# A lag of one step in the differential attention loop, and inverse roots by logarithm and exponential in both normed loops

## The chip, the cores and the metric

The kernel runs on one core of one Trainium2 chip. The metric is the device time of one execution in microseconds (us); less is better. A core has five engines with instruction queues of their own: TensorE (PE, its weight loads PEld), VectorE (DVE), ScalarE (ACT), GpSimd (POOL) and SyncE (SP, which issues the DMAs). They meet only at semaphores.

## The reference, cut to what matters

The model is a latent transformer of four layers. In each, 8 sequences of 64 tokens attend to a context of 8 x 1601 rows (cross-attention), then to themselves, then pass a feed-forward part. The cross-attentions differ in kind. Layer 0 norms each of 16 heads of 128 columns of the keys by its root mean square. Layers 1 and 3 have a mask. Layer 2 (called differential here, "dca" in the code) norms each head of 16 columns of the keys to mean 0 and variance 1, with a gain and a bias behind it, and treats the last 16 context rows apart. The part of the reference that the change touches is this, for every row of the context and every head:

```
layer 0:  k = k * rsqrt(mean(k*k over 128) + 1e-5) * gk
layer 2:  k = (k - mean(k)) * rsqrt(var(k over 16) + 1e-6) * w + b
p = softmax(q k / sqrt(d)) over the context;  out = p v
```

## The kernel before, in words

All four cross-attentions go through one function, `context_columns` (L352), which writes one software pipeline out as a flat list of steps and gives each engine its own copy of it. A step `i` is one tile of 128 context rows for 8 heads x 64 queries, so a score tile is 128 x 512. A group is the NT tiles of one sequence and one half of the heads; a batch is two groups (SPAN = 2 NT steps), and there are 8 batches. In the differential loop NT is 13 (the last tile has 49 rows), so SPAN is 26 and there are 208 steps behind a lead of 26. Each engine runs its step's operations in the order of its own block, and a delayed operation of tile i is simply written at step i + delay.

In a step of the differential loop the engines do this.
- PE: the score matmul of tile i into one of 3 banks (L512), after `maxed` of tile i - 3; the value matmuls of tile i - VAL (L525); in the first group of a batch the key and value projection of a tile of the next batch (L480), after the value copy and the bias add two tiles back; in the second group the turning of one pair of normed key tiles (L492). At a group's edge PE turns the 128 x 512 maxima (L544), spreads the reduced maximum (L553, into a single bank, so it also waits until the last tile of the group before has been subtracted), turns the sums (L562) and spreads the inverse sums (L570).
- ACT: at a group's edge the copy of the value sums (L620), the exponential of tile i - EXP (L629), the copy of the scores from the bank into `probs`, a ring of 20 tiles (L648), the copy of the projected values (L592), the square of the biased keys (L599), and the copy of turned keys with gain and bias (L607).
- DVE: the subtraction of the maximum for tile i - SUB (L710), the running maximum (L737; L735 for a group's first tile), which waits for ACT's copy of the same tile, the bias add of the projected keys (L673), and two steps later the sum of squares (L679). Once per batch it makes the mean square (L685) and, from ACT's square root (L633), the inverse root by a reciprocal (L690) and one Newton step of four operations (L691 to L694).
- POOL: adds the exponentials to a running sum (L810) and scales the keys by the inverse root (L795), two tiles a step.

SUB, EXP and VAL are NT + 3, NT + 4 and NT + 5. Counted from the step r = 0 that projects a batch's first tile, the roots fall at r = 14 (mean square), 15 (square root) and 16 (inverse), POOL's scaling at r = 17 to 23, turning and copying at r = 18 to 24, and the batch's first score at r = 26.

The loop of layer 0 (kind "rms") has the same frame; there PE projects the keys of the next batch for their squares alone (L466, squares L583, sums L664), and the inverse root scales the scores when they are copied.

ACT works with one set of function tables at a time; an instruction ACT_TABLE_LOAD stands in the trace wherever it changes from exponential to square root or back.

Of the kernel before, what the change touches and what calls it, by code (L numbers as in the profile page):

```python
# [8 lines left out]
ALU = mybir.AluOpType  # L9
# [342 lines left out]
def context_columns(nc, M, A, kind, scale, W, source):  # L352
# [9 lines left out]
    NI = NG * NT  # L362
    SUB, EXP, VAL = NT + 3, NT + 4, NT + 5
    RING, BANKS, KEYS = 20, 3, 3 if norm else 2
    V_BANKS, M_BANKS = ((3, 7), (5, 6)) if kind == "mask" else ((3,), (5,))
    T_BANK, X_BANK = 4, 6
    HALF = 2 * BANK
    LEAD = {"mask": 0, "rms": SPAN + 4, "dca": SPAN}[kind]
# [3 lines left out]
    with ExitStack() as ctx:  # L372
# [12 lines left out]
        if dca:  # L385
# [4 lines left out]
            rk, var, aid = (sb(n, [P, 1, NT, HEADS]) for n in ("rk", "key_var", "key_aid"))  # L390
        SLOTS = 3 if norm else 1
        with stage(nc, "ready", "scored", "by_act",
                   "by_dve", "maxed", "top_turned", "most_ready", "most_spread", "shifted", "exped", "valued", "summed",
                   "value_kept", "sum_turned", "sum_ready", "sum_clamped", "rest_ready", "rest_spread", "divided", "folded",
                   "projected", "squared", "reduced", "var_ready", "root_ready", "step", "scaled", "vals_kept", "keys_biased",
                   "keys_scaled", "keys_turned", "keys_kept") as (block, S):
# [60 lines left out]
            def _(pe):  # L457
# [38 lines left out]
                for i in STEPS:  # L496
                    if i == 0 and norm:
                        pe.wait_ge(S["squared"], LEAD)
                    if 0 <= i < NI:
                        g, s, t, lo, hi, m = at(i)  # L500
                        if i % SPAN == 0:
                            if dca:
                                pe.wait_ge(S["keys_kept"], len(PAIRS) * (s + 1))
                            else:
                                pe.wait_ge(keys_in[s % KEYS], 16 * (s // KEYS + 1))
                        if i >= BANKS:
                            if norm:
# [26 lines left out]
                    if key_tile(i, 0):  # L534
                        project_keys(*key_tile(i, 0))
                    if key_pair(i, NT + 5):
                        turn_keys(*key_pair(i, NT + 5))
                    g = due(i, NT)
                    if g is not None:
# [6 lines left out]
                        last.then_inc(S["top_turned"], 1)  # L546
                    g = due(i, NT + 2)
                    if g is not None:
# [29 lines left out]
            def _(act):  # L578
# [32 lines left out]
                if kind == "mask":  # L611
                    act.wait_ge(S["ready"], 1)
                for i in STEPS:
                    g = due(i, NT + VAL)
# [9 lines left out]
                    if 0 <= i - EXP < NI:  # L624
# [4 lines left out]
                        nc.scalar.activation(x, x, ACT.Exp, bias=bias, scale=scale).then_inc(S["exped"], 1)  # L629
                    s = key_stats(i, 3 if dca else 1)  # L630
                    if s is not None:
                        act.wait_ge(S["var_ready"], s + 1)
                        nc.scalar.sqrt(rk[:, s % SLOTS, :, :], var[:, s % SLOTS, :, :]).then_inc(S["root_ready"], 1)  # L633
                    if 0 <= i < NI and i % NT in BY_ACT:
# [14 lines left out]
                    if half_of(i):  # L649
                        square_half(*half_of(i))  # L650
                    if key_tile(i, 0):
                        keep_values(*key_tile(i, 0))
                    if key_tile(i, 1):
                        square_keys(*key_tile(i, 1))
                    if key_pair(i, NT + 5):
                        keep_keys(*key_pair(i, NT + 5))

            @block.vector
            def _(dve):
# [21 lines left out]

                def mean_square(s):
                    y, width, eps = var[:, s % SLOTS, :, :], (HD if norm else 16), (1e-5 if norm else 1e-6)
                    dve.wait_ge(S["reduced"], (SPAN if norm else NT) * (s + 1))
                    nc.vector.tensor_scalar(y, y, 1.0 / width, eps, ALU.mult, ALU.add).then_inc(S["var_ready"], 1)  # L685

                def inverse_root(s):
                    y, v, x = (z[:, s % SLOTS, :, :] for z in (rk, var, aid))
                    dve.wait_ge(S["root_ready"], s + 1)
                    step(nc.vector.reciprocal(y, y))  # L690
                    step(nc.vector.tensor_tensor(x, y, y, ALU.mult))  # L691
                    step(nc.vector.tensor_tensor(x, x, v, ALU.mult))
                    step(nc.vector.tensor_scalar(x, x, -0.5, 1.5, ALU.mult, ALU.add))
                    nc.vector.tensor_tensor(y, y, x, ALU.mult).then_inc(S["scaled"], 1)  # L694

                if kind == "mask":
                    dve.wait_ge(source.first_in, 16)
                    nc.vector.tensor_scalar(hidden[:, :, :], hidden8[:, :, :], -NEG, NEG, ALU.mult, ALU.add).then_inc(S["ready"], 1)
                    dve.wait_ge(S["ready"], 1)
                else:  # L700
                    nc.vector.memset(var[:, :, :, :], 1.0).then_inc(S["ready"], 1)
                    dve.wait_ge(S["ready"], 1)
                for i in STEPS:
                    if 0 <= i - SUB < NI:
# [5 lines left out]
                        nc.vector.tensor_tensor(x, x, M.bank[M_BANKS[g % len(M_BANKS)]][0:m, :], ALU.subtract).then_inc(S["shifted"], 1)  # L710
                    if 0 <= i < NI:
                        g, s, t, lo, hi, m = at(i)
                        x, bank, kept = top[0:m, g % 2, :], M.bank[i % BANKS][0:m, :], probs[0:m, i % RING, :]
                        if t not in BY_ACT:
                            dve.wait_ge(S["scored"], i + 1)
                            if i >= RING:
                                dve.wait_ge(S["valued"], i - RING + 1)
                                dve.wait_ge(S["summed"], i - RING + 1)
# [6 lines left out]
                        wait_kept(dve, i)  # L725
                        if t == 0 and g >= 2:
                            dve.wait_ge(S["top_turned"], g - 1)
                        if t > 0:
                            dve.wait_ge(S["maxed"], i)
                        if kind == "mask" and t == 0:  # L730
# [12 lines left out]
                    if key_tile(i, 2):  # L743
                        reduce_keys(*key_tile(i, 2))
                    s = key_stats(i, 2 if dca else 1)
                    if s is not None:
                        mean_square(s)
                    s = key_stats(i, 4 if dca else 2)
                    if s is not None:
                        inverse_root(s)  # L750
                    turned = M.bank[T_BANK].rearrange("p (b c) -> p b c", b=4)
                    g = due(i, NT + 1)
                    if g is not None:
# [35 lines left out]
            def _(pool):  # L789
# [8 lines left out]
                for i in STEPS:  # L798
                    if 0 <= i - VAL < NI:
                        j = i - VAL  # L800
                        g, s, t, lo, hi, m = at(j)
                        a, x = acc[0:m, g % 2, :], probs[0:m, j % RING, :]
                        pool.wait_ge(S["exped"], j + 1)
                        if t == 0:
                            if g >= 2:
                                pool.wait_ge(S["sum_turned"], g - 1)
                            nc.gpsimd.tensor_copy(a, x).then_inc(S["summed"], 1)  # L807
                        else:
                            pool.wait_ge(S["summed"], j)
                            nc.gpsimd.tensor_tensor(a, a, x, ALU.add).then_inc(S["summed"], 1)  # L810
                    if key_pair(i, NT + 4):
                        scale_keys(*key_pair(i, NT + 4))

# [2097 lines left out]
```

## Time and profile before

| | us |
|---|---|
| median of 3 runs | 3456.58 |
| lowest and highest run | 3451.17 and 3458.02 |
| the profiled execution, its own time | 3450.75 |
| its span, first to last instruction | 3449.0 |
| granted TensorE clock, mean over the span | 0.928 |

A span is cut into stretches by the times in the trace. The loop of layer 0 runs from 86 to 883 us, the differential loop from 2019 to 2583 us. A row of the timeline gives start, duration, engine, line, operation, and in square brackets how long the engine had sat idle and who released it. A matmul here is a float32 one, which stands as two passes ("x2"). The engines' durations overlap their neighbours' a little, so the distance between two starts is what an operation costs in a full queue.

### The profile page before, as it was taken

The page shows a single profiled execution, that of the slowest core. Times are in us where ns is not written, and L with a number is a line of the kernel's source. Part 1 is how long each engine was busy: PE and PEld are TensorE (multiplying, and loading weights), DVE is VectorE, ACT ScalarE, POOL GpSimd, SP SyncE. Part 2 cuts the span into 40 slices and gives each one's busy share as a digit, 9 for nine tenths or more (in the row PEclk, how much of TensorE's full clock was granted, in tenths as well). Part 3 has the DMA queues.
Part 4 walks back from the last instruction along what each step waited for, and adds up shares of the span by engine and source line. Part 5 has one row for each costly group of instructions (what it writes and reads, how often), then busy time and mean ns, then how long its engine had stood idle before and what let it go on. Part 6 is the DMA issues. An engine that isn't in the chain of part 4 may idle for free. (4 is left out here: it accounts for less than half of the span.)

```text
span 3449.0 us, 34408 instructions
## 1 busy us (share of the span) xinstructions
PE 2934.5 (85%) x10305; PEld 1458.9 (42%) x10306; DVE 2316.0 (67%) x3735; ACT 1689.9 (49%) x3381; POOL 1176.4 (34%) x992
## 2 busy tenths in 40 slices
PE   7999999998898989999942267888876699999897
PEld 3344444443555654444431132333334444444564
DVE  4688888889166537888567647777776368886143
ACT  2556665565243226666420236666652156665243
POOL 0023333336100004666533004655571036666002
PEclk9999999999899999999976579999987899999998
DMA  2100000000150011010010100000001211100401
GB/s 107 37 0 20 20 20 20 20 11 1 51 141 1 1 70 50 30 39 30 1 63 12 39 10 20 11 10 11 1 1 44 83 40 39 39 30 1 113 1 44
DMA packets 73481, 110.48 MB, mean 32 GB/s; under 512 B 15792, under 2 KB 61776, under 8 KB 71888
## 3 DMA queue, kind: packets, MB, share of 16 engines
q1 hardware_dynamic: 73296, 108.29, 9.7%
q8 instruction: 83, 1.36, 0.2%
q14 instruction: 102, 0.84, 0.1%
HBM read 107.23 MB, written 1.05 MB: 31 GB/s over the span
## 5 line engine op out<-in xcount | busy, mean ns | idle before, releaser
L810 POOL TENSOR_TENSOR acc<-acc,probs 128x512 f32<-128x512 f32 (+2 forms) x768 | 982.8, 1280 | 764.1 <-ACT probs L629 731.3
L529 PE MATMUL psum<-probs,ctx_rows 128*128 128x512 f32 (+1 forms) x1248 | 633.7, 594 | 17.4 <-ACT probs L629 7.7
L512 PE MATMUL psum<-QT,ctxT 128*128 128x512 f32 (+1 forms) x1248 | 634.1, 594 | 4.5 <-ACT ksq L583 2.7
L710 DVE TENSOR_TENSOR probs<-probs,psum 128x512 f32<-128x512 f32 (+2 forms) x832 | 558.3, 675 | 7.2 <-PE psum L553 7.0
L648 ACT COPY probs<-psum 128x512 f32<-128x512 f32 (+2 forms) x624 | 362.9, 582 | 204.6 <-PE psum L512 201.1
L466 PE MATMUL psum<-wk_sb,ctxT 128*128 128x512 f32 (+1 forms) x832 | 389.6, 596 | 10.5 <-ACT ksq L583 9.3
L529 PEld LDWEIGHTS psum<-probs,ctx_rows 128*128 128x128 f32 (+1 forms) x1248 | 233.8, 190 | 320.9 <-issue 283.6
L733 DVE SCALAR_TENSOR_TENSOR top<-psum,hidden,top 128x512 f32<-128x512 f32 (+1 forms) x384 | 287.5, 749 | 121.7 <-ACT probs L648 118.8
L583 ACT ACTIVATE ksq<-psum 128x1024 f32<-128x1024 f32 (+1 forms) x208 | 212.7, 1023 | 284.9 <-PE psum L466 277.3
L629 ACT ACTIVATE probs<-probs,hidden 128x512 f32<-128x512 f32 (+1 forms) x416 | 299.0, 723 | 56.7 <-DVE probs L710 54.7
L807 POOL COPY acc<-probs 128x512 f32<-128x512 f32 x64 | 39.2, 613 | 840.6 <-ACT probs L629 840.6
L512 PEld LDWEIGHTS psum<-QT,ctxT 128*128 128x128 f32 (+1 forms) x1248 | 216.7, 186 | 226.0 <-issue 206.8
L629 ACT ACTIVATE probs<-probs 128x512 f32<-128x512 f32 (+2 forms) x416 | 259.8, 627 | 57.6 <-DVE probs L710 57.0
L664 DVE TENSOR_REDUCE key_var<-ksq 128x8 f32<-128x1024 f32 (+1 forms) x208 | 251.7, 1211 | 16.2 <-ACT ksq L583 16.2
L466 PEld LDWEIGHTS psum<-wk_sb,ctxT 128*128 128x128 f32 (+1 forms) x832 | 153.0, 186 | 221.5 <-issue 164.1
L512 PE MATMUL psum<-QT,keysT 128*128 128x512 f32 (+1 forms) x416 | 230.9, 639 | 1.2 <-ACT keysT L607 1.2
L737 DVE TENSOR_TENSOR top<-probs,top 128x512 f32<-128x512 f32 x192 | 145.0, 755 | 94.0 <-ACT probs L644 89.5
L737 DVE TENSOR_TENSOR top<-psum,top 128x512 f32<-128x512 f32 x192 | 132.2, 688 | 105.1 <-ACT probs L648 104.6
L795 POOL TENSOR_TENSOR kn<-kn,rk 128x256 f32<-128x256 f32 (+1 forms) x104 | 62.7, 625 | 266.4 <-DVE rk L694 266.4
L480 PE MATMUL psum<-wkv,ctxT 128*128 128x512 f32 (+1 forms) x208 | 115.7, 643 | 5.6 <-ACT vals L592 3.7
L644 ACT ACTIVATE probs<-psum,rk 128x64 f32<-128x64 f32 x512 | 111.4, 335 | 0.8 <-PE psum L512 0.8
L525 PEld LDWEIGHTS psum<-probs,vals 128*32 128x32 f32 (+1 forms) x1664 | 34.0, 111 | 182.2 <-issue 82.9
(440 smaller groups left out, 3910.7 us busy)
## 6 DMA issues: line engine op xcount, KB each, us to landing
ctx_rows<-in_ctx_rows SPq DMA_DIRECT2D x24, 832.0 KB, 4.5
ctxT<-in_ctx_T SPq DMA_DIRECT2D x24, 800.5 KB, 5.2
ctxT<-in_ctx_T SPq DMA_DIRECT2D x8, 792.5 KB, 4.4
wq_sb<-in_L_xattn_Wq SPq DMA_DIRECT2D x3, 2048.0 KB, 7.5
wo_sb<-in_L_xattn_Wo SPq DMA_DIRECT2D x3, 2048.0 KB, 9.4
wd<-in_L_ffn_wd SPq DMA_DIRECT2D x1, 3072.0 KB, 11.7
w_q<-in_L_attn_w_aq SPq DMA_DIRECT2D x8, 256.0 KB, 3.1
w_o<-in_L_attn_w_ao SPq DMA_DIRECT2D x1, 2048.0 KB, 10.3
```

The lines of the kernel that those rows point to most:

```text
L466: last = nc.tensor.matmul(M.bank[bank + j][0:hi - lo, :], ctxT[:, s % KEYS, lo:hi], wk[:, half * HALF + j * BANK:half * HALF + (j + 1) * B ...
L480: nc.tensor.matmul(M.bank[X_BANK + t % 2][0:hi - lo, :], ctxT[:, s % KEYS, lo:hi], wkv[:, :], start=True, stop=True).then_inc(S["projected ...
L512: nc.tensor.matmul(M.bank[i % BANKS][0:m, :], key, M.QT[:, s, HG * (g % U):HG * (g % U + 1), :], start=True, stop=True).then_inc(S["scored ...
L529: last = nc.tensor.matmul(M.bank[V_BANKS[g % len(V_BANKS)]], rows[0:m, s % 2, t, :], probs[0:m, j % RING, :], start=t == 0, stop=t == NT - 1)
L583: nc.scalar.square(ksq[0:hi - lo, v % 2, :], flat[0:hi - lo, bank * BANK:bank * BANK + HALF]).then_inc(S["squared"], 1)
L629: nc.scalar.activation(x, x, ACT.Exp, bias=bias, scale=scale).then_inc(S["exped"], 1)
L648: nc.scalar.copy(probs[0:m, i % RING, :], M.bank[i % BANKS][0:m, :]).then_inc(S["by_act"], 1)
L664: nc.vector.tensor_reduce(var[0:hi - lo, s % SLOTS, t, HG * half:HG * (half + 1)], ksq[0:hi - lo, v % 2, :].rearrange("p (h d) -> p h d", ...
L710: nc.vector.tensor_tensor(x, x, M.bank[M_BANKS[g % len(M_BANKS)]][0:m, :], ALU.subtract).then_inc(S["shifted"], 1)
L733: last = nc.vector.scalar_tensor_tensor(x, bank, hidden[0:m, s, t:t + 1], x, ALU.add, ALU.max)
L737: last = nc.vector.tensor_tensor(x, kept if norm else bank, x, ALU.max)
L810: nc.gpsimd.tensor_tensor(a, a, x, ALU.add).then_inc(S["summed"], 1)
```

## The change

In the differential loop a constant LAG of 1 is added. DVE takes the running maximum of tile i - 1 at step i instead of that of tile i, and all that follows from the maximum (its turning, its spread, SUB, EXP, VAL) moves one step. ACT copies the projected values one step later, and the turned keys one step later. The score matmul of the first group of a batch waits for the pair of turned keys that it reads, not for all seven.

In both normed loops the mean square, the square root and the reciprocal are replaced: ACT computes the logarithm of (sum / width + eps) and then the exponential of -0.5 times it, DVE makes one Newton step from it with four operations. A table set that holds both functions is named at the start of ACT's block. In the differential loop the roots move one step earlier: logarithm and exponential at r = 14, Newton at r = 15.

```diff
-    SUB, EXP, VAL = NT + 3, NT + 4, NT + 5
+    LAG = 1 if dca else 0
+    SUB, EXP, VAL = NT + 3 + LAG, NT + 4 + LAG, NT + 5 + LAG
...
-    HALF = 2 * BANK
+    HALF, TURN = 2 * BANK, NT + 5
...
-                        if i % SPAN == 0:
-                            if dca:
-                                pe.wait_ge(S["keys_kept"], len(PAIRS) * (s + 1))
-                            else:
-                                pe.wait_ge(keys_in[s % KEYS], 16 * (s // KEYS + 1))
+                        if dca and i % SPAN < NT:
+                            pe.wait_ge(S["keys_kept"], len(PAIRS) * s + t // 2 + 1)
+                        if i % SPAN == 0 and not dca:
+                            pe.wait_ge(keys_in[s % KEYS], 16 * (s // KEYS + 1))
...
-                    g = due(i, NT)
+                    g = due(i, NT + LAG)
...
-                    g = due(i, NT + 2)
+                    g = due(i, NT + LAG + 2)
...
+                else:
+                    nc.scalar.preload_act_table_set("natural_log_exp_and_others")
+                    act.wait_ge(S["ready"], 2)
...
-                    s = key_stats(i, 3 if dca else 1)
+                    s = key_stats(i, 2 if dca else 1)
                     if s is not None:
-                        act.wait_ge(S["var_ready"], s + 1)
-                        nc.scalar.sqrt(rk[:, s % SLOTS, :, :], var[:, s % SLOTS, :, :]).then_inc(S["root_ready"], 1)
+                        y = rk[:, s % SLOTS, :, :]
+                        act.wait_ge(S["reduced"], (SPAN if norm else NT) * (s + 1))
+                        if s >= SLOTS:
+                            act.wait_ge(S["keys_scaled"] if dca else S["by_dve"], (NT if dca else U * (NT - len(BY_ACT))) * (s - SLOTS + 1))
+                        nc.scalar.activation(y, var[:, s % SLOTS, :, :], ACT.Ln, bias=tiny[:, 0:1], scale=1.0 / WIDTH).then_inc(S["logged"], 1)
+                        act.wait_ge(S["logged"], s + 1)
+                        nc.scalar.activation(y, y, ACT.Exp, bias=0.0, scale=-0.5).then_inc(S["root_ready"], 1)
...
-                    if key_tile(i, 0):
-                        keep_values(*key_tile(i, 0))
+                    if key_tile(i, 1):
+                        keep_values(*key_tile(i, 1))
...
-                    if key_pair(i, NT + 5):
-                        keep_keys(*key_pair(i, NT + 5))
+                    if key_pair(i, TURN + 1):
+                        keep_keys(*key_pair(i, TURN + 1))
...
-                def mean_square(s):
-                    y, width, eps = var[:, s % SLOTS, :, :], (HD if norm else 16), (1e-5 if norm else 1e-6)
-                    dve.wait_ge(S["reduced"], (SPAN if norm else NT) * (s + 1))
-                    nc.vector.tensor_scalar(y, y, 1.0 / width, eps, ALU.mult, ALU.add).then_inc(S["var_ready"], 1)
...
-                    step(nc.vector.reciprocal(y, y))
                     step(nc.vector.tensor_tensor(x, y, y, ALU.mult))
-                    step(nc.vector.tensor_tensor(x, x, v, ALU.mult))
-                    step(nc.vector.tensor_scalar(x, x, -0.5, 1.5, ALU.mult, ALU.add))
-                    nc.vector.tensor_tensor(y, y, x, ALU.mult).then_inc(S["scaled"], 1)
+                    step(nc.vector.scalar_tensor_tensor(x, v, EPS * WIDTH, x, ALU.add, ALU.mult))
+                    step(nc.vector.scalar_tensor_tensor(x, x, -0.5 / WIDTH, y, ALU.mult, ALU.mult))
+                    nc.vector.scalar_tensor_tensor(y, y, 1.5, x, ALU.mult, ALU.add).then_inc(S["scaled"], 1)
...
+                    n = i - LAG
+                    if 0 <= n < NI:
+                        g, s, t, lo, hi, m = at(n)
+                        x, bank, kept = top[0:m, g % 2, :], M.bank[n % BANKS][0:m, :], probs[0:m, n % RING, :]
...
-                    s = key_stats(i, 2 if dca else 1)
-                    if s is not None:
-                        mean_square(s)
-                    s = key_stats(i, 4 if dca else 2)
+                    s = key_stats(i, 3 if dca else 2)
                     if s is not None:
                         inverse_root(s)
...
-                    g = due(i, NT + 1)
+                    g = due(i, NT + LAG + 1)
```

## Rows read from the trace of the kernel before

**Rows 1.** Costliest groups of the page: busy us, mean ns | idle before, releaser.

```profile
L810 POOL TENSOR_TENSOR acc<-acc,probs 128x512 f32<-128x512 f32 (+2 forms) x768 | 982.8, 1280 | 764.1 <-ACT probs L629 731.3
```

**Rows 2.** Stretches: length, busy us (x count) of PE, PEld, DVE, ACT, POOL; PEclk, DMA.

```profile
198.00:790.00 592.00, 578.04 (x1480) 257.44 (x1479) 512.41 (x679) 355.82 (x755) 196.40 (x162) 1.00 0.05 16
2109.40:2513.90 404.50, 345.97 (x2116) 133.20 (x2114) 310.11 (x589) 272.45 (x582) 234.36 (x235) 0.95 0.03 9
2197.54:2203.19 5.65, 5.65 (x42) 2.08 (x42) 3.88 (x9) 3.37 (x8) 2.38 (x3) 1.00 0.00 0
2218.90:2224.60 5.70, 5.61 (x25) 2.17 (x25) 3.36 (x5) 2.99 (x5) 1.26 (x1) 0.55 0.01 1
2228.97:2242.10 13.13, 12.05 (x99) 5.09 (x98) 10.25 (x19) 11.88 (x26) 12.99 (x17) 1.00 0.00 0
```

**Rows 3.** Waits between 2109.4 and 2513.9 us: total, times, longest.

```profile
DVE top L737 <- ACT probs L648: 82.3, 96, 1.8
ACT vals L592 <- DVE kn L673: 79.1, 66, 1.6
...
PE psum L553 <- DVE probs L710: 22.5, 6, 3.8
```

**Rows 4.** Timeline of ACT in a step that projects keys.

```profile
2201.98 0.58 ACT L648 COPY probs<-psum 128x512 f32<-128x512 f32 x1
2203.70 0.37 ACT L592 COPY vals<-psum 128x256 f32<-128x256 f32 x1 [1.14 <-DVE kn L673]
```

**Rows 5.** Timeline of DVE in the same step.

```profile
2202.59 0.69 DVE L737 TENSOR_TENSOR top<-psum,top 128x512 f32<-128x512 f32 x1 [0.88 <-ACT probs L648]
2203.19 0.41 DVE L673 TENSOR_TENSOR kn<-psum,krow 128x256 f32<-128x256 f32 x1
```

**Rows 6.** Timeline of PE, one batch: scores of r = 25, 0, 10, 11 and 13.

```profile
2172.17 1.06 PE L512 MATMUL psum<-QT,keysT 128*49 128x512 f32 x2
...
2173.52 1.12 PE L512 MATMUL psum<-QT,keysT 128*128 128x512 f32 x2
...
2201.70 1.02 PE L512 MATMUL psum<-QT,keysT 128*128 128x512 f32 x2
...
2203.97 1.02 PE L512 MATMUL psum<-QT,keysT 128*128 128x512 f32 x2
...
2209.13 1.12 PE L512 MATMUL psum<-QT,keysT 128*128 128x512 f32 x2
```

**Rows 7.** Timeline of PE from there to the next batch's first score.

```profile
2218.99 1.09 PE L553 MATMUL psum<-ident,most 128*128 128x128 f32 x4 [3.74 <-DVE probs L710]
...
2227.36 0.66 PE L492 MATMUL psum<-ident,kn 128*128 128x128 f32 x4 [1.34 <-POOL kn L795]
2227.86 0.60 PE L562 MATMUL psum<-ident,acc 128*128 128x128 f32 x4
...
2242.12 1.12 PE L512 MATMUL psum<-QT,keysT 128*128 128x512 f32 x2
```

**Rows 8.** Timeline of ACT at the roots of that batch.

```profile
2216.16 1.28 ACT L633 ACT_TABLE_LOAD   x1
```

**Rows 9.** Timeline of DVE at the roots of that batch.

```profile
2216.43 1.23 DVE L685 TENSOR_SCALAR key_var<-key_var 128x208 f32<-128x208 f32 x1
...
2223.05 1.44 DVE L690 RECIPROCAL rk<-rk 128x208 f32<-128x208 f32 x1
2224.53 0.37 DVE L691 TENSOR_TENSOR key_aid<-rk 128x208 f32<-128x208 f32 x1
```

**Rows 10.** Timeline of PE in the first batch: scores of r = 0 and 13.

```profile
2049.67 2.08 PE L512 MATMUL psum<-QT,keysT 128*128 128x512 f32 x2 [1.22 <-ACT keysT L607]
...
2078.34 1.13 PE L512 MATMUL psum<-QT,keysT 128*128 128x512 f32 x2
```

**Rows 11.** Timeline at a batch's roots in the loop of layer 0.

```profile
313.74 0.38 ACT L633 ACTIVATE rk<-key_var 128x208 f32<-128x208 f32 x1 [2.12 <-DVE key_var L685]
...
315.08 1.98 PE L466 MATMUL psum<-wk_sb,ctxT 128*128 128x512 f32 x4 [0.75 <-ACT ksq L583]
```

More of the change, by code:

```diff
@@ L391, in context_columns @@
         SLOTS = 3 if norm else 1
+        if kind != "mask":
+            WIDTH, EPS = (HD, 1e-5) if norm else (16, 1e-6)
+            tiny = sb("key_eps", [P, 1])
         with stage(nc, "ready", "scored", "by_act",
@@ L394, in context_columns @@
                    "value_kept", "sum_turned", "sum_ready", "sum_clamped", "rest_ready", "rest_spread", "divided", "folded",
-                   "projected", "squared", "reduced", "var_ready", "root_ready", "step", "scaled", "vals_kept", "keys_biased",
+                   "projected", "squared", "reduced", "logged", "root_ready", "step", "scaled", "vals_kept", "keys_biased",
                    "keys_scaled", "keys_turned", "keys_kept") as (block, S):
@@ L535, in _ @@
                         project_keys(*key_tile(i, 0))
-                    if key_pair(i, NT + 5):
-                        turn_keys(*key_pair(i, NT + 5))
-                    g = due(i, NT)
+                    if key_pair(i, TURN):
+                        turn_keys(*key_pair(i, TURN))
+                    g = due(i, NT + LAG)
                     if g is not None:
@@ L650, in _ @@
                         square_half(*half_of(i))
-                    if key_tile(i, 0):
-                        keep_values(*key_tile(i, 0))
+                    if key_tile(i, 1):
+                        keep_values(*key_tile(i, 1))
                     if key_tile(i, 1):
                         square_keys(*key_tile(i, 1))
-                    if key_pair(i, NT + 5):
-                        keep_keys(*key_pair(i, NT + 5))
+                    if key_pair(i, TURN + 1):
+                        keep_keys(*key_pair(i, TURN + 1))
             @block.vector
@@ L700, in _ @@
                 else:
+                    nc.vector.memset(tiny[:, :], EPS).then_inc(S["ready"], 1)
                     nc.vector.memset(var[:, :, :, :], 1.0).then_inc(S["ready"], 1)
-                    dve.wait_ge(S["ready"], 1)
+                    dve.wait_ge(S["ready"], 2)
                 for i in STEPS:
@@ L710, in _ @@
                         nc.vector.tensor_tensor(x, x, M.bank[M_BANKS[g % len(M_BANKS)]][0:m, :], ALU.subtract).then_inc(S["shifted"], 1)
-                    if 0 <= i < NI:
-                        g, s, t, lo, hi, m = at(i)
-                        x, bank, kept = top[0:m, g % 2, :], M.bank[i % BANKS][0:m, :], probs[0:m, i % RING, :]
+                    n = i - LAG
+                    if 0 <= n < NI:
+                        g, s, t, lo, hi, m = at(n)
+                        x, bank, kept = top[0:m, g % 2, :], M.bank[n % BANKS][0:m, :], probs[0:m, n % RING, :]
                         if t not in BY_ACT:
[L715 to L718, printed above, removed]
+                            dve.wait_ge(S["scored"], n + 1)
+                            if n >= RING:
+                                dve.wait_ge(S["valued"], n - RING + 1)
+                                dve.wait_ge(S["summed"], n - RING + 1)
                             dve.wait_ge(S["scaled"], s + 1)
@@ L724, in _ @@
                                                     ALU.mult).then_inc(S["by_dve"], 1)
-                        wait_kept(dve, i)
+                        wait_kept(dve, n)
                         if t == 0 and g >= 2:
@@ L728, in _ @@
                         if t > 0:
-                            dve.wait_ge(S["maxed"], i)
+                            dve.wait_ge(S["maxed"], n)
                         if kind == "mask" and t == 0:
@@ L810, in _ @@
                             nc.gpsimd.tensor_tensor(a, a, x, ALU.add).then_inc(S["summed"], 1)
-                    if key_pair(i, NT + 4):
-                        scale_keys(*key_pair(i, NT + 4))
+                    if key_pair(i, TURN - 1):
+                        scale_keys(*key_pair(i, TURN - 1))
 def heads_out(nc, M, wv, wo, kv_heads, fetched):
```

## The prediction

> **What bounds the kernel now.** I read the page first, then the stretches of the two loops that the diff touches, then their waits, and then the timeline of one batch, engine by engine. The reader should see that the two loops are bound in different ways.
>
> The loop of layer 0 is bound by TensorE: 578.04 of 592 us between 198 and 790 us are matmul, at a granted clock of 1.00, the upper of its two levels, 2.4 GHz [rows 2]. At most 14 us can be won there by anything that leaves the matmuls alone. The differential loop is not: in six batches between 2109.4 and 2513.9 us matmul has 345.97 of 404.5 us, so 58.5 us are gaps, and the clock is 0.95, so some of the rest is matmul at half speed [rows 2].
>
> Three places in a batch (404.5 / 6 = 67.4 us) make the gaps. First, the 13 steps that project keys. There ACT and DVE wait for each other: DVE's maximum waits 0.88 us for ACT's copy of the scores, DVE's bias add is written behind the maximum, ACT's copy of the values waits 1.14 us for the bias add, and ACT's next copy of scores is written behind that [rows 4, 5]. The waits sum to 82.3 and 79.1 us [rows 3]. Neither engine is full: two steps of DVE, 5.65 us, hold 3.88 us of DVE and 3.37 us of ACT [rows 2], so a step takes 2.82 us though DVE needs 1.94 and ACT 1.69. PE alone needs 2.27 us, the distance of two scores while it runs ahead [rows 6]. PE cannot run ahead for more than three banks, so the round of ACT and DVE sets the step. Second, the roots: PE stands 3.74 us before the spreading of the maximum [rows 7], six times, 22.5 us in all [rows 3], and behind it runs at a clock of 0.55, mostly the lower level, 1.2 GHz, for 5.7 us [rows 2]. Third, the turning of the keys, which POOL sets: it is busy for 12.99 of 13.13 us [rows 2].
>
> **The change part by part.** The sum is made against the profiled execution, 3450.75 us around a span of 3449.0, which lies 5.8 us under the median of 3456.58; I carry the sum over to the median.
>
> *Maximum and value copy a step later, six batches.* The maximum of tile i - 1 no longer waits for the copy of the same step, and the value copy no longer for the bias add of the same step; the round now spans three steps. So each engine does its own work: DVE 1.94, ACT 1.69, PE 2.27 us. PE is the limit, and what hides the others' work is a reserve of 0.33 us a step. The first group becomes 13 x 2.27 = 29.5 us and four small transposes at its edges, at most 0.60 us each [rows 7], taken as 2.0 together: 31.5. Before, it ran from 2173.52 to 2209.13, 35.6 us [rows 6]. Gain 4.1 a batch. Bounds: 0 if another round holds the step, 4.3 if the transposes are shorter.
>
> *Roots, six batches.* Removed on ACT: two table loads of 1.28 us, one before the root and one before the next exponential [rows 8]. Removed on DVE: the mean square, 1.23 us here, and the reciprocal, 1.44 us [rows 9]. Added on ACT: a second function, of the 0.38 us that the square root takes [rows 11]; that the logarithm reads its bias from memory, no row shows, and I give it at most another 0.38. DVE keeps four small operations of 0.37 us [rows 9]. But Newton and the maximum's reduction now fall into one step, with Newton written ahead. From the end of the last square the path to PE's spread is: sum of squares 0.4, logarithm and exponential 0.9, copy of scores 0.6, maximum 0.6, Newton 1.6, reduction 0.7, subtraction of the last tile 0.7: 5.5 us. PE, counted from there, has some 3.5 us of matmuls before it needs it (two bare steps of 1.35, the distance from r = 25 to r = 0 [rows 6], and the turning of the maxima). So PE still waits, some 2.0 us instead of 3.74, or 2.8 if POOL holds the first Newton operation for one addition. I take 2.4 and leave the slow clock behind the wait as it is, 2.2 us.
>
> From r = 13 to the first turning PE then needs six bare steps and two transposes, 9.0 us, plus 2.4 and 2.2, so 13.6, against 2227.36 - 2209.13 = 18.2 [rows 6, 7]. Gain 4.6. Bounds: 2.3 if the chain is 2.3 longer, 7 if the slow clock goes as well.
>
> *Turning, six batches.* Newton ends about 7 us after the score of r = 13, PE arrives for the first turning at 13.6, so POOL is some 4 us ahead and PE's own work counts: the stretch of 14.8 us (2227.36 to 2242.12 [rows 7]) at PE's share of 12.05 in 13.13 [rows 2] is 13.5. Gain 1.3; bounds 0 and 1.3. The price of the copy a step later is nothing here: a turning needs the bank of the pair two before, and ACT, with 11.88 of 13.13 us, keeps up with a slower POOL [rows 2]. The ring of 20 tiles loses a step of reserve, since the values move from step i + 18 to i + 19. If this cover is gone, ACT's copy waits for POOL's addition (1.28 us [rows 1]), and the turning stays at POOL's 14.8.
>
> Per batch 4.1 + 4.6 + 1.3 = 10.0, six batches 60 us.
>
> *First batch.* Its first group ran 28.7 us [rows 10], without values and so with less for PE; by the same round I take 4 us there and 3.5 us in its second group, whose roots stall as the others do: 7.5; bounds 3 and 9.
>
> *Lead and end.* Before the first score nothing covers the roots: the reciprocal and the mean square go, 1.7 us, and the score no longer waits for the last copy of keys, 1.2 us [rows 10]. Gain 2.9. At the end POOL has one more addition left when the scores are through, 1.3 us [rows 1] lost.
>
> *Loop of layer 0.* Here the table load before the root is over before ACT's wait of 2.12 us for the mean square ends, and PE's gap behind it is 0.75 us, released by the square that follows the root [rows 11]. Ahead of this square now stand two functions, 0.9 us, where 0.38 and the mean square's 0.3 stood: 0.2 us more in each of seven batches. In the lead the reciprocal's 1.4 us go. Together 0; bounds +3 and -5 (the gaps of 0.75).
>
> The Trainium skill ("ScalarE: Activation LUTs", section "Table sets: the hidden batching unit") says that exponential and square root in turn cost a load at every switch, while logarithm and exponential share a set. The trace agrees on the load, 1.28 us [rows 8]; by the rule as it stands the loop of layer 0 would gain some 2 x 1.28 us in seven batches, 18 us, and the sum would be 18 lower.
>
> The Trainium skill ("GPSIMD Engine Reference", section "Key points") also speaks against one edit: GpSimd shares its memory interfaces with VectorE instructions that have two inputs there, and all four Newton operations are such. The trace shows something alike in the mean square's 1.23 us beside POOL's additions [rows 9]; by this rule Newton would cost 0.9 us more a batch, 5 us in all.
>
> Sum: -60 - 7.5 - 2.9 + 1.3 + 0 = -69, so 3382 by the profiled execution, 3456.58 - 69 = 3388 by the median. I predict 3389.
>
> **The rivals.**
> *The round persists.* Another pair of waits, such as PE's projection behind ACT's value copy two tiles back, holds the key steps at 2.8 us. For it: ACT's copy is now written a step later and PE stands behind it. Against it: PE has 2.27 us more of its own work in between. The gain is then 69 - 6 x 4.1 - 4 = 40: 3416.
> *The ring or the chain of the roots eats the second group.* POOL is full while keys turn [rows 2], and one step of reserve is gone; Newton delays the reduction. Then the second groups keep their 33 us: 69 - 6 x 5.9 - 3.5 = 30: 3427.
> *PE's own work alone counts.* The roots hide, and with the gap the slow clock goes: 2.4 + 2.2 us in six batches and some in the first, 28 us of which I believe half at most: 69 + 15 = 84: 3373. For it: 58.5 us of gaps and 5 per cent of clock make about 80 us of room [rows 2].
> *Tables on the path in layer 0.* By the mechanism of the loads, ACT would be what PE waits for there; at most PE's 14 us [rows 2] go, less what the lead takes: -12 more, 3377. This is what the skill's rule would make of it. Against it: the load ends inside a wait [rows 11].
> *Slower: the clock.* If a denser stream of matmuls in the differential loop were granted the lower level, a batch whose PE work is some 54 us at full speed would cost more than 67.4 from a mean clock of about 0.85 on (54 / 0.85 and 4 us of waits); at 0.75 it is 76, 8.6 x 6 = 52 us lost: 3508. Against it: the layer 0 loop runs denser at 1.00, and so does this loop while PE does not wait [rows 2].
>
> **How the numbers follow.** My forecast (3379 to 3404) 0.55; round persists 0.15; second group keeps its time 0.10; PE's work alone 0.11; tables 0.03; the clock or another loss 0.04; a cancelling of gains and losses 0.02. The likeliest gives the time, 3389. The range from 3370 to 3422 takes in PE's work alone, the tables and the persisting round and leaves out the rest. This kernel's runs scatter by 7 us, and about 0.2% (7 us) is what can be told from no change. Faster 0.94, within 0.2% 0.02, slower 0.04.
>
> **What would show it.** In the profile after: scores 2.3 us apart in key steps, with DVE's maximum and ACT's value copy no longer waiting for each other; no table load inside either loop; PE's wait before the spread near 2.4 us with a slow stretch behind it; POOL's wait for the inverse root gone; a batch near 57 us; layer 0 within 5 us of before. The prediction is wrong if key steps stay above 2.6 us, if ACT's copies of scores wait for POOL, or if a wait of more than 4 us stands before the spread.

## The result, and the profile after

The changed kernel takes 3399.21 us (median of four runs, 3395.0 to 3400.63), the kernel before 3456.04 in the runs beside it: ratio 0.9836, 95% interval 0.9819 to 0.9853, 57 us faster. The forecast was 3389, its range 3370 to 3422. The profiled span falls from 3449.0 to 3398.1, 51 us: the profiled execution of before lies 5.3 us under the median of its runs, that of after 0.6 us above.

Where it came from, in us, between instructions of TensorE that stand in both traces:

| stretch | before | after | change | predicted |
|---|---|---|---|---|
| loop of layer 0 | 796.5 | 795.4 | -1.1 | 0 |
| differential loop: first projection to first score | 30.3 | 28.2 | -2.1 | -2.9 |
| its first batch | 57.6 | 46.2 | -11.4 | -7.5 |
| six batches | 404.55 | 370.3 | -34.2 | -60 |
| last batch and end | 71.6 | 69.2 | -2.4 | +1.3 |

Together -51 where -69 was forecast. The six batches gave little more than half of their term. Stretches of the kernel after (length, busy us and count of PE, PEld, DVE, ACT, POOL, granted clock, DMA), to be held against [rows 2]: layer 0, the six batches, the stretch behind the spread, the turning.

```profile
198.00:790.00 592.00, 576.42 (x1476) 256.39 (x1474) 502.70 (x665) 337.88 (x739) 194.91 (x160) 1.00 0.05 16
2087.93:2458.25 370.32, 339.83 (x2116) 132.77 (x2112) 314.10 (x576) 260.29 (x577) 236.52 (x235) 0.94 0.03 10
2255.00:2260.32 5.32, 5.32 (x25) 2.08 (x25) 3.62 (x6) 1.88 (x4) 3.73 (x6) 0.57 0.00 0
2260.32:2273.40 13.08, 13.08 (x108) 6.09 (x106) 11.81 (x18) 12.25 (x27) 12.03 (x14) 1.00 0.01 2
```

TensorE's gaps shrink from 58.5 to 30.5 us. The waits in these batches (total, times, longest) say what is left:

```profile
ACT probs L659 <- PE psum L515: 72.6, 90, 2.3
PE psum L556 <- DVE probs L716: 27.9, 6, 4.7
DVE top L744 <- ACT probs L659: 18.0, 31, 1.3
```

The value copy's wait for the bias add, 79.1 us [rows 3], is gone and the maximum's fell from 82.3 to 18.0; ScalarE now waits for TensorE, which means that TensorE sets the key steps. But nearly all of TensorE's gaps are one wait: the spread of the maximum, 27.9 us where 22.5 stood. TensorE in one batch, as in [rows 6, 7]:

```profile
2212.05 1.12 PE L515 MATMUL psum<-QT,keysT 128*128 128x512 f32 x2
...
2231.68 1.02 PE L515 MATMUL psum<-QT,keysT 128*128 128x512 f32 x2
...
2233.95 1.02 PE L515 MATMUL psum<-QT,keysT 128*128 128x512 f32 x2
...
2243.74 1.12 PE L515 MATMUL psum<-QT,keysT 128*128 128x512 f32 x2
...
2255.00 1.09 PE L556 MATMUL psum<-ident,most 128*128 128x128 f32 x4 [4.65 <-DVE probs L716]
...
2260.32 0.66 PE L496 MATMUL psum<-ident,kn 128*128 128x128 f32 x4
...
2273.72 1.12 PE L515 MATMUL psum<-QT,keysT 128*128 128x512 f32 x2
```

Key steps are 2.27 us apart, the first group takes 31.7 us (31.5 forecast), the turning 13.4 (13.5); from r = 13 to the first turning it is 16.6 where 13.6 was forecast. ScalarE and VectorE at the roots of that batch show why:

```profile
2245.65 0.42 ACT L602 ACTIVATE ksq<-kn 49x256 f32<-49x256 f32 x1
...
2247.99 0.47 ACT L642 ACTIVATE rk<-key_var,key_eps 128x208 f32<-128x208 f32 x1 [1.40 <-DVE key_var L690]
```

```profile
2247.55 0.40 DVE L690 TENSOR_REDUCE key_var<-ksq 49x16 f32<-49x256 f32 x1
...
2249.37 0.69 DVE L744 TENSOR_TENSOR top<-psum,top 128x512 f32<-128x512 f32 x1 [0.82 <-ACT probs L659]
2249.98 1.47 DVE L696 TENSOR_TENSOR key_aid<-rk 128x208 f32<-128x208 f32 x1
2251.48 1.37 DVE L697 SCALAR_TENSOR_TENSOR key_aid<-key_var,key_aid 128x208 f32<-128x208 f32 x1
2252.88 0.37 DVE L698 SCALAR_TENSOR_TENSOR key_aid<-key_aid,rk 128x208 f32<-128x208 f32 x1
2253.29 0.38 DVE L699 SCALAR_TENSOR_TENSOR rk<-rk,key_aid 128x208 f32<-128x208 f32 x1
...
2254.18 0.67 DVE L716 TENSOR_TENSOR probs<-probs,psum 49x512 f32<-49x512 f32 x1
```

GpSimd at that time, two additions from 2249.95 to 2252.62, one behind the other:

```profile
2249.95 2.67 POOL L814 TENSOR_TENSOR acc<-acc,probs 128x512 f32<-128x512 f32 x2 [2.01 <-ACT probs L635]
```

The first two Newton operations take 1.47 and 1.37 us while GpSimd adds, the last two 0.37 and 0.38 when it is through.

In layer 0 (timeline at a batch's roots, as [rows 11]) nothing of this happens, since GpSimd has a gap there; the gap of TensorE is 0.94 us where 0.75 stood:

```profile
311.32 1.98 PE L470 MATMUL psum<-wk_sb,ctxT 128*128 128x512 f32 x4 [0.94 <-ACT ksq L586]
...
313.01 0.36 DVE L696 TENSOR_TENSOR key_aid<-rk 128x208 f32<-128x208 f32 x1
```

### The profile page after: what moved, and what is told of

Read it like the earlier page. It is cut to its first block and busy times, and to the rows that moved or that the text cites. A ratio compares the mean times of both kernels' runs of the same rounds, so it can differ in the third digit from the quotient of the medians.

```text
span 3398.1 us, 34475 instructions
## 1 busy us (share of the span) xinstructions
PE 2928.2 (86%) x10306; PEld 1460.1 (43%) x10306; DVE 2306.3 (68%) x3705; ACT 1661.5 (49%) x3370; POOL 1177.2 (35%) x992
## 3 DMA queue, kind: packets, MB, share of 16 engines
HBM read 107.23 MB, written 1.05 MB: 32 GB/s over the span
## 5 line engine op out<-in xcount | busy, mean ns | idle before, releaser
L532 PE MATMUL psum<-probs,ctx_rows 128*128 128x512 f32 (+1 forms) x1248 | 634.1, 594 | 16.6 <-ACT probs L635 6.8
L2778 POOL TENSOR_TENSOR X<-X,z 128x256 f32<-128x256 f32 x32 | 23.3, 728 | 246.1 <-ACT z L2768 244.9
```

The lines of the kernel that those rows point to most:

```text
L532: last = nc.tensor.matmul(M.bank[V_BANKS[g % len(V_BANKS)]], rows[0:m, s % 2, t, :], probs[0:m, j % RING, :], start=t == 0, stop=t == NT - 1)
```

## The experiments

Theory A: two things were won, the round of the key steps and the roots, and the rest is lost at the spread because the Newton step is both in its way and slowed by GpSimd. Rivals: one half of the change does all; the Newton step is slow for another reason; the place of the step, not its length, is what counts.

**The halves.** The new roots alone (`roots_only`):

```diff
-    LAG = 1 if dca else 0
+    LAG = 0
...
-                    if key_tile(i, 1):
-                        keep_values(*key_tile(i, 1))
+                    if key_tile(i, 0):
+                        keep_values(*key_tile(i, 0))
```

(copies of keys likewise in the old step, logarithm at r = 15, Newton at r = 16).

> The roots of both loops are new, but the differential loop has no lag, values and keys are copied in the steps of before, and logarithm and Newton stand at r = 15 and r = 16 as the square root and the reciprocal did. Theory A (the key steps' gain comes from the lag, the new roots give the lead and a shorter chain at the batch's edge): key steps stay at 2.8 us; the reciprocal, the mean square and the loads of tables leave the chain, so 2 us in each of six batches and some 4 in the lead and the first batch, 3456 - 16 = 3440 (3430 to 3450). Rival B (the table loads were what held the loop): key steps fall too, below 3420.

3429.31 us, ratio 0.9929 (0.9914 to 0.9944): 25 us, just past the edge of theory A's range and far from the rival's. Its waits in the batches (total, times, longest) are those of before, and its first groups still take 34 to 36 us; here and for the versions below they are counted from 2087.9 to 2458.3 us, where the changed kernel has its six batches, which is about six batches of theirs:

```profile
DVE top L744 <- ACT probs L659: 83.5, 102, 1.8
...
ACT vals L595 <- DVE kn L684: 79.7, 66, 1.8
```

Maxima and copies alone, with the square root and reciprocal of before (`lag_only`):

> The lag and the later copies stay, both loops have the roots of before (mean square at r = 14, square root at r = 15, reciprocal and Newton at r = 16). Theory A: first groups take 31.7 us as in the changed kernel, that is about 4 us in six batches and 4.6 in the first; and since Newton stands at r = 16 behind the subtraction of the last tile, PE's wait before the spread is short (below 2 us), while the turning waits longer for POOL: 3400 (3392 to 3412), about what the whole change gives. Rival C (the new roots carry a good part of the gain in the second groups): 3415 to 3430.

3409.26 us, ratio 0.9872 (0.9856 to 0.9889): 45 us, as expected. The spread waits 0.94 us there, but the first turning waits 1.80 for GpSimd:

```profile
2193.36 0.62 PE L556 MATMUL psum<-ident,most 128*128 128x128 f32 x4 [0.94 <-DVE probs L714]
...
2198.41 0.97 PE L496 MATMUL psum<-ident,kn 128*128 128x128 f32 x4 [1.80 <-POOL kn L800]
```

Each half is worth something alone; together they give 57 and not 70.

**Which edit breaks the round.** The value copy in its old step, the lag kept (`lag_values_same`, the second hunk above alone):

> The changed kernel with one of its three moves undone: ScalarE copies a tile's value half in the step of its projection again (the maxima a step later, the turned keys a step later and the new roots stay). The kernel before took 3455, the changed one 3399, the one with the new roots alone 3429. Theory A, the lag alone breaks the round: it was score copy, maximum, bias of the same step's keys, value copy, and with the maximum a step behind, VectorE's bias no longer stands behind the copy of that step; the key steps stay at 2.27 us and the time is 3394 to 3406. Rival B, the value copy breaks it: ScalarE then waits for VectorE's bias again in each of 13 key steps, the steps go back to some 2.7 to 2.8 us, 13 x 0.45 x 6 = 35 us, and the time is 3425 to 3437.

3394.85 us, ratio 0.9826 (0.981 to 0.9842). The other way about, no lag but late copies (`values_late_no_lag`: LAG = 0, logarithm at r = 15, Newton at r = 16):

> The other half: maxima in the step of their score as before, with the value copies and the copies of turned keys a step later and the new roots (logarithm and exponential at the third step of the second group, the Newton step at the fourth, since the last sum of squares stands behind the maximum here). Theory A, the lag is what counts: a round subtraction, exponential, score copy, maximum, next subtraction is left on the two engines, with only one step to go round in, so the key steps stay at 2.6 to 2.8 us and the time is 3418 to 3432, near the 3429 of the new roots alone. Rival B, either edit is enough, since the round that the waits showed went through the value copy: key steps of 2.3 us and 3395 to 3410.

3378.66 us, ratio 0.9781 (0.9767 to 0.9796), under both expected ranges. Scores of key steps, first of `lag_values_same`, then of `values_late_no_lag`:

```profile
2171.86 1.02 PE L515 MATMUL psum<-QT,keysT 128*128 128x512 f32 x2
...
2174.13 1.02 PE L515 MATMUL psum<-QT,keysT 128*128 128x512 f32 x2
```

```profile
2171.57 1.02 PE L515 MATMUL psum<-QT,keysT 128*128 128x512 f32 x2
...
2173.84 1.02 PE L515 MATMUL psum<-QT,keysT 128*128 128x512 f32 x2
```

Theory A as written for the second run is wrong: either edit alone brings the key step to 2.27 us (first groups of 32.35 and 31.64 us), since each cuts the one round that went through bias add, value copy and maximum. With the lag alone ScalarE's wait (total, times, longest) still stands in the trace and costs nothing:

```profile
ACT vals L595 <- DVE kn L684: 59.7, 73, 1.3
```

Without the lag it is even 20 us faster than the changed kernel, and its waits of TensorE show that the spread is not the place any more:

```profile
PE psum L496 <- POOL kn L799: 12.5, 18, 1.0
PE psum L556 <- DVE probs L716: 8.3, 7, 1.2
```

Newton runs there at r = 16, behind the subtraction that the spread waits for, and GpSimd happens to be idle, so each operation takes 0.36 to 0.38 us.

**The place of the Newton step or its length.** First the place (`newton_later`):

```diff
-                    s = key_stats(i, 3 if dca else 2)
+                    s = key_stats(i, 4 if dca else 2)
```

> The changed kernel with one edit: in the differential loop Newton runs at r = 16 instead of r = 15, so behind the maximum's reduction and behind the subtraction of the last tile for which PE's spread waits. Theory A (Newton's 3.7 us stand in the chain to the spread): PE's wait before the spread falls from 4.65 us to about 1, and with it part of the slow clock; six batches win 3.5 to 5 us each, 3399 - 25 = 3374 (3366 to 3384). Rival D (POOL's scaling is the next to be late, so the wait only moves to the first turning): 3393 to 3402.

3401.11 us, ratio 0.9845 (0.983 to 0.986): no gain, though the spread's wait falls to 1.05 us:

```profile
2251.83 0.62 PE L556 MATMUL psum<-ident,most 128*128 128x128 f32 x4 [1.05 <-DVE probs L716]
```

The loss comes back further on. VectorE, GpSimd and TensorE in the same batch:

```profile
2260.38 6.90 DVE L773 TENSOR_TENSOR rest_apart<-rest,pair 128x128 f32<-128x128 f32 x1
```

```profile
2265.93 1.21 POOL L799 TENSOR_TENSOR kn<-kn,rk 128x256 f32<-128x256 f32 x2
2268.62 1.27 POOL L814 TENSOR_TENSOR acc<-acc,probs 128x512 f32<-128x512 f32 x1 [1.49 <-ACT probs L635]
```

```profile
2267.34 0.43 PE L573 MATMUL psum<-ident,rest_apart 128*32 128x128 f32 x8 [1.87 <-DVE rest_apart L773]
2268.54 2.08 PE L515 MATMUL psum<-QT,keysT 128*128 128x512 f32 x2 [0.77 <-DVE top L744]
```

A small product with two operands in SBUF, 0.29 us where GpSimd is idle, lasts 6.90 us: until GpSimd, working without a gap since 2254.65, stops at 2267.14. This happens once in each of the six batches (6.89 to 6.91 us; 1.27 or 1.28 in the version without the lag), and TensorE's two waits for it are 15.7 us in all.

Then the length, the place kept (`newton_psum`: ScalarE writes its exponential a second time, to a free PSUM bank, and each of the four operations has one of its two operands there):

```diff
-                    step(nc.vector.tensor_tensor(x, y, y, ALU.mult))
+                    step(nc.vector.tensor_tensor(xp, yp, y, ALU.mult))
```

> The changed kernel, but in the differential loop each Newton operation reads one of its operands from a free bank of PSUM, so that none has two inputs in SBUF; ACT writes the root twice for it (0.3 us more). Theory E (the 1.47 and 1.37 us of the first two operations are waits for POOL's additions, which use the same way into SBUF): all four operations take 0.4 us, the wait before the spread falls by about 1.8 us, six batches win 1.5 to 2.5 us each: 3388 (3383 to 3392). Rival F (something else holds these operations): durations and time as in the changed kernel, 3397 to 3402.

3382.22 us, ratio 0.9791 (0.9776 to 0.9806), a little better than expected. VectorE's first and last Newton operation and its spread of the inverse sums, and TensorE's spread:

```profile
2243.18 0.37 DVE L705 TENSOR_TENSOR psum<-psum,rk 128x208 f32<-128x208 f32 x1
...
2244.41 0.37 DVE L708 SCALAR_TENSOR_TENSOR rk<-psum,key_aid 128x208 f32<-128x208 f32 x1
...
2253.16 5.26 DVE L782 TENSOR_TENSOR rest_apart<-rest,pair 128x128 f32<-128x128 f32 x1
```

```profile
2246.11 0.62 PE L556 MATMUL psum<-ident,most 128*128 128x128 f32 x4 [2.56 <-DVE probs L725]
2246.57 1.02 PE L515 MATMUL psum<-QT,keysT 128*128 128x512 f32 x2
```

Four operations in 1.6 us instead of 3.7, and the wait falls by just this, 4.65 to 2.56. The spread of the inverse sums is caught for 5.26 us in this batch; in the other five it takes 1.21.

With GpSimd made light instead (`pool_thin`; it adds 64 of 512 columns in the differential loop, so most of the sums are left out):

```diff
-    nc.gpsimd.tensor_tensor(a, a, x, ALU.add).then_inc(S["summed"], 1)
+    w = 64 if dca else a.shape[1]
+    nc.gpsimd.tensor_tensor(a[:, 0:w], a[:, 0:w], x[:, 0:w], ALU.add).then_inc(S["summed"], 1)
```

> The changed kernel, Newton untouched, but in the differential loop GpSimd adds 64 of the 512 columns of each tile: it leaves most of the sums out. Theory C, the Newton step is long (3.7 us instead of 1.6) only because its operations with two operands in SBUF stand behind GpSimd's additions of 1.27 us: each then takes 0.37 to 0.38, the wait before the spread falls from 4.65 to 2.3 to 2.7 us, the spread of the inverse sums takes 0.3 us, and the time is that with the operand in PSUM or a little under, 3374 to 3386. Rival, they are long for another reason (ScalarE's writes, the place in the step): they stay at 1.4 us, and the time at 3392 to 3402.

3372.19 us, ratio 0.9753 (0.9737 to 0.9769), a little under the range; the spread waits 2.71 us. GpSimd's additions (busy, mean ns | idle), then the untouched Newton operations:

```profile
L815 POOL TENSOR_TENSOR acc<-acc,probs 128x64 f32<-128x64 f32 x140 | 46.0, 328 | 220.7 <-ACT probs L635 220.7
```

```profile
2243.96 0.52 DVE L696 TENSOR_TENSOR key_aid<-rk 128x208 f32<-128x208 f32 x1
2244.52 0.37 DVE L697 SCALAR_TENSOR_TENSOR key_aid<-key_var,key_aid 128x208 f32<-128x208 f32 x1
```

So it is GpSimd's work beside them, and nothing in the operations or ScalarE, that made them long. Shown from both sides.

**The other operations that GpSimd holds.** The reciprocal written to PSUM, and the closing product written over its PSUM block, with the Newton step as in the changed kernel (`rest_psum`):

```diff
-    step(nc.vector.reciprocal(z, z))
+    inverse = M.bank[T_BANK][:, 0:4]
+    step(nc.vector.reciprocal(inverse, z))
...
-    step(nc.vector.tensor_tensor(x, x, M.bank[T_BANK][:, 0:P], ALU.mult))
+    step(nc.vector.tensor_tensor(y, x, y, ALU.mult))
```

> The changed kernel with two other operations of VectorE given one operand in PSUM instead of two in SBUF: the spread of the inverse sums over head pairs (its reciprocal is written to four columns of the turning bank) and the two closing additions (the product is written over the turned block). The Newton operations stay in SBUF. They took 1.21 and up to 1.8 us beside GpSimd's additions, 0.3 and 0.23 without. Theory A, the place that sets the pace is the first spread of the second group, which waits 4.65 us for the Newton step: the time is that of the changed kernel, 3394 to 3402. Rival B, every such delay stands in VectorE's row and counts, 1.5 to 2 us in each of 12 groups: 3376 to 3388.

3393.31 us, ratio 0.9825 (0.9811 to 0.984), nearly as theory A had it: the spread still waits 4.65 us. Both together (`all_psum`):

> The Newton step with one operand in PSUM (alone that gave 3382) and the same for the spread of the inverse sums and the closing additions. With the Newton step alone the profile showed the spread of the inverse sums 5.26 us long once GpSimd had no gap, TensorE's product with it 0.88 us late and the next score 0.78 us late in each batch. Theory E, these two waits go: 1.66 x 6 = 10, so 3372, with 3368 to 3376. Rival F, GpSimd's scaling of keys and adding is the pace there by then and the waits move to the turnings: 3378 to 3384.

3379.93 us, ratio 0.9788 (0.9773 to 0.9802), not to be told from the Newton step alone. The two waits on which theory E counted 10 us had stood in one batch of six only, 1.7 us in all, so the 10 were never there: a sampled batch multiplied by six once more. And this batch ran slowly behind the same wait of 2.56 us, behind which the batch shown of `newton_psum` had not:

```profile
2249.37 1.09 PE L556 MATMUL psum<-ident,most 128*128 128x128 f32 x4 [2.56 <-DVE probs L725]
2250.25 1.91 PE L515 MATMUL psum<-QT,keysT 128*128 128x512 f32 x2
```

**All of it.** Newton later and all operands in PSUM (`all_psum_later`, the hunks above together):

> The Newton step a step later as in the run that came out at 3401, but with one operand of it, of the spread of the inverse sums and of the closing additions in PSUM. That run's profile had the loss back in two places: the spread of the inverse sums 6.90 us long beside GpSimd, TensorE's product with it 1.87 us late and the next score 0.77 us late. Theory C: these go, 2.64 x 6 = 16 us, and the slow clock behind them (scores of 2.08 us instead of 1.02, some 1 us a batch): 3374 to 3382. Rival: the turnings behind GpSimd (0.83 and twice 0.52 us a batch) take their place: 3386 to 3396.

3366.96 us, ratio 0.9743 (0.9728 to 0.9757), 7 us under the range. TensorE's waits that are left (total, times, longest):

```profile
PE psum L556 <- DVE probs L725: 6.3, 6, 1.0
PE psum L496 <- POOL kn L811: 6.2, 12, 0.5
```

The same without the lag, Newton at r = 16 and at r = 15:

> Maxima in the step of their score again, value and key copies late, Newton at the fourth step (that run came out at 3378.7), and all operands in PSUM as above. There the Newton operations already took 0.37 us each, GpSimd being idle behind them, and the spread of the inverse sums 1.28 us without a wait of TensorE for it. Theory G, what is left is GpSimd itself: TensorE waits 1.01, 0.56 and 0.52 us before turnings: 3374 to 3382. Rival, VectorE's time in the second group still counts: 3364 to 3373.

> The same with the Newton step one step earlier, so that GpSimd begins to scale keys some 2 us earlier, while TensorE does its products. Theory G: the waits before turnings, 13.1 us in six batches, shrink to under 4 us: 3365 to 3372. Rival, Newton then stands ahead of VectorE's first subtractions of the new group, and TensorE waits for the exponentials instead: 3375 to 3385.

3376.64 us (0.9769, 0.9754 to 0.9784) and 3366.36 us (0.9741, 0.9727 to 0.9756): theory G both times. In the second TensorE's groups (busy, mean ns | idle) wait 2.0 us for GpSimd where 12.9 stood in the first:

```profile
L496 PE MATMUL psum<-ident,kn 128*128 128x128 f32 (+1 forms) x158 | 25.9, 282 | 2.0 <-POOL kn L811 2.0
...
L556 PE MATMUL psum<-ident,most 128*128 128x128 f32 x56 | 8.6, 276 | 9.2 <-DVE probs L725 9.2
```

This and the run at 3366.96 are the fastest versions, 90 us under the kernel before and 32 under the changed one. The lag is in one and not in the other.

## Why the prediction was right, and where a size was off

The time lies in the range, 10 us from the forecast, but some of that is luck. The parts are 18 us short of their sum; 6 of these do not show in the medians, because the profiled execution of before was a fast one; and the first batch and the end gave 7.6 us that were not forecast. One of the prediction's own signs of being wrong came true: "a wait of more than 4 us stands before the spread", it is 4.65. Two signs of its being right did not: a batch takes 61.7 us and not 57, and GpSimd's wait for the inverse root is not gone but fell from 22.7 to 6.8 us in six batches.

*Key steps:* right. 2.27 us as forecast, first group 31.7 for 31.5. That both edits were needed, as "the round now spans three steps" may be read, is refuted: either is enough.

*Roots:* the term that was mis-sized, "So PE still waits, some 2.0 us instead of 3.74 ... I take 2.4". It waits 4.65. The step within it is "Newton 1.6" in the chain from the last square to the spread, with one addition's hold-up as the upper bound. The chain took 8.9 us instead of 5.5 (2246.07 to 2255.00): the last sum of squares was through after 1.9 us and not 0.4, because VectorE had work without a gap and came to it late; logarithm, exponential and score copy 1.4 for 1.5; maximum 0.6; Newton 3.7 for 1.6, held twice; reduction and subtraction 1.3 for 1.4. Against it TensorE had 4.3 us of work, not 3.5. That Newton's part is worth 2.1 us is shown by the run with operands in PSUM; the late sum of squares was read from the trace only, and no run took it away. From r = 13 to the first turning this makes 16.6 for 13.6, 18 us in six batches; the gain of 18.2 - 16.6 = 1.6 us lies under the term's lower bound of 2.3.

*The rest of the six batches:* 7 us of the 26 that are missing were never there. The batch that I measured took 68.6 us before [rows 6, 7], the mean of six is 404.5 / 6 = 67.4 [rows 2], as the text itself has it; a gain taken from one batch and multiplied by six should have been scaled to the mean. Its first group was one of the long ones, 35.6 us where the mean of the six is 34.9, so the key steps gained 3.3 us a batch and not 4.1.

*What made up for it:* the first batch gained 11.4 for 7.5, most of the surplus in its second group (6.8 for 3.5; the first, with steps of 1.72 us as no values are multiplied, 4.6 for 4), and the end 2.4 where a loss of 1.3 was forecast. Neither surplus was tested. *Turning* and *lead* came out within a microsecond.

*Layer 0:* right, 1.1 us. The loads did go (one is left in each loop's start), but what hid them before [rows 11] made them free. By the Trainium skill's rule on table sets ("ScalarE: Activation LUTs", section "Table sets: the hidden batching unit") it would have been 18, by the prediction's estimate; the trace does not agree.

*The rivals:* the round did not persist. Of the second, "Newton delays the reduction" is what happened, at 3.0 us a batch and not 5.9. "PE's own work alone", 3373, is about what the two fastest versions reach, 3366 and 3367. The clock did not fall where TensorE was dense: 1.00 in the turning, with 13.08 of 13.08 us busy.

The sentence on GpSimd, priced at 0.9 us a batch, of which the sum took in about half (2.4 between 2.0 and 2.8), had the mechanism: measured 2.1. The Trainium skill ("SBUF — State Buffer", section "Who interferes with whom") has an instruction of VectorE with both inputs in SBUF contend with GpSimd's reads, and one with a single such input, outside the two-port modes, not; the Newton step at 3.7 and 1.6 us agrees.

## What to carry to other kernels

When an edit moves a short VectorE operation with two operands in SBUF to a place beside GpSimd, price the hold-up and not its own duration (here one addition for each of two Newton operations, and GpSimd's whole remaining run for one product), or give it one operand in PSUM; moving it alone handed the loss to the next such operation. A cross-engine round may be broken by one edit, as either of two did here, and waits that remain by name may cost nothing: judge by the engine that sets the step. Take a gain per batch from the mean batch, and follow what the shortened chain passes through next.

## What was unexpected of the hardware

The engines meet not only at semaphores: GpSimd held up VectorE with none between them. VectorE did not always get in between two GpSimd instructions: the product of 0.29 us took 1.21 us in each of the six batches of the changed kernel, but 5.9 to 6.9 in each of two others (`lag_only`, `newton_later`), through a queue of GpSimd instructions of 0.6 to 1.28 us each without a gap. The Trainium skill ("SBUF — State Buffer", section "SBUF: two separate sides") has the loser blocked for the whole of the other's instruction; here it was nine in a row. What decides between the two cases no run shows.

In the six batches, TensorE's granted clock in the 5 us from the spread on went with the wait ahead of it. After waits of 0.93 to 1.24 us it was 1.00 in all 36 batches of six kernels; after 2.48 to 2.72 us it was 1.00 in 4 of 24 and 0.50 to 0.73 in the others; after 4.65 us it was 0.50 to 0.73 in all 18. In the first and the last batch it did not go by this wait alone: in the changed kernel 1.00 after 2.92 us and 0.50 after 0.80. At 0.55, five microseconds lose some 2.2. By an estimate from these rows, cutting the wait from 4.65 to 1.05 is worth 3.6 + 2.2 = 5.8 us a batch, 35 in six; the six batches of the run at 3366.96 took 26.7 us less than those of the changed kernel, so part of it was lost again; 6.2 us are the waits before turnings, which the changed kernel has not.
